# Four graph layers on one core: the attention weights of three stages turned by transposing DMAs

## The chip, the cores and the metric

One core of a Trainium2 chip runs the whole kernel in one launch. The metric is device time in microseconds. The core's engines are PE (matmuls and transposes), PEld (its weight loads), DVE, ACT, POOL and SP; SP and POOL issue the DMAs.

## The reference

1250 nodes with 768 features each pass four blocks; each block is `x = layernorm(x + layer(x))`. Layer 0 aggregates messages with a softmax per channel and has a two-layer perceptron. Layers 1 to 3 each hold two graph attention (GAT) layers. A GAT layer, cut to what matters:

```python
h = (x @ W).reshape(N, heads, d_out)
e = leaky_relu(as_n[src] + ad_n[dst], 0.2)
ex = exp(e - segment_max(e, dst)[dst])
alpha = ex / segment_sum(ex, dst)[dst]
out = segment_sum(alpha[:, :, None] * h[src], dst)
```

The stages of this case are three of the six GAT layers: `t1a` (layer 1, first GAT: 4 heads of 512 channels), `t1b` (layer 1, second: 1 head of 768) and `t3b` (layer 3, second: 1 head of 768, the last stage).

## The kernel before, in words

**Dense attention.** The kernel works on a dense 1280 x 1280 matrix of (destination, source) per head, ten row tiles of 128 destinations (T = 10, NP = 1280). A **unit** `u` is one head and one row tile; t1a has U = 40, t1b and t3b have 10. A row of logarithms of edge counts (`logc`, the mask row: 128 x 1280 f32, 640 KB, from DRAM) keeps out what is no edge.

**One unit, in class `Attention` (L657).** DVE: `upper` (L858) makes the logits, `greatest` (L868) adds the mask row and takes the row's peak. ACT: `exps` (L802) takes the exponential and the row's sum. The sums over sources need the weights with the source on the partitions, so PE turns the unit's 128 x 1280 f32 weights in ten 128 x 128 transposes into PSUM (`turn`, L745), in three groups of 4, 4 and 2. ACT casts each group to f16 (`highs`, L818, tile `pt_hi`), DVE subtracts to get the low half (`low`, L877, `pt_lo`), and PE's `sums` (L768 to L770) multiply: for each of ten source tiles high x high, high x low and low x high of the f16 halves of the features. In t1a a unit has one chunk of 512 columns, in t1b and t3b two of 512 and 256. DVE's `invert` and `finish` (L902) scale the result. The other three stages (t2a, t2b, t3a) use f32 weights and one matmul per source tile (L766); the change leaves them as they are.

**What is doubled.** The logit tile and `pt_hi`, `pt_lo` have two slots (`u % 2`); mask rows have a ring of 3 (t1a) or 4 (t1b, t3b). PE turns one unit ahead of the sums: its list in a step is `turn(u + 1)`, `sums(u)`, then other work of the stage.

**The order of the work.** Each stage is a block in which every engine has its own list, written out by hand, and semaphores join them. What the lists hold beside a unit's own work:

- t1a (L1825 to L2106): PE also turns the finished row of unit s - 1 (`turn_row`, L1917) and multiplies that of unit s - 2 with the next layer's weights (`products`, L1934 to L1936); ACT and DVE take an ELU (L1969, L2022, L2024), halve the projection's weights (L1992, L2083) and add the products up (L2043). DVE starts a step `s` with `low(s + 1)`, `upper(s + 2)`, `greatest(s + 2)`.
- t1b (L2124 to L2296): DVE starts step `u` with `low(u + 1)`, adds a bias row (L2267), then `upper`, `greatest`, then `chain(u)`, which finishes the unit and takes the layernorm's statistics (L1291), and, for u < 6, halves block `u` of the next projection's weights (`v_weights`, L1068 and L1072, which raises `w_split`). Normalising and projecting lag by five units.
- t3b (L2813 to L2888): DVE does `chain(u - 1)`, the bias row (L2876), `upper(u + 2)`, `greatest(u + 2)`, then `low(u + 1)`. At the end SP stores the ten rows.

**SP's list.** In t1a: three mask rows, four weight blocks, then `load_unit(u)` for every unit, which loads the mask row of unit u + 3 once unit `u`'s slot is free (plus rows of the next head at some units). In t3b the same without weights, then the stores. In t1b, `row_and_weights` loads row `u` of x (384 KB) and block `u` of the projection's weights (384 KB); the weights have two slots, so from block 2 on SP waits first:

```python
if k >= self.natural:
    sp.wait_ge(self.w_split, k - self.natural + 1)
```

(L1034, with `natural` = 2.) Its loop in t1b is `row_and_weights(u + 2)`, then `load_unit(u)`, after `row_and_weights(0)`, `row_and_weights(1)` and one mask row.

Of the kernel before, what the change touches and what calls it, by code (L numbers as in the profile page):

```python
# [13 lines left out]
P = 128  # L14
# [8 lines left out]
def bass_gnn_kernel(nc: bass.Bass, ins, out: bass.AP):  # L23
# [10 lines left out]
    with root:  # L34
# [622 lines left out]
        class Attention:  # L657


            def __init__(self, room, name, H, C, scores, logc_rows, bias_d, loops=True, ring=3, fifths=2, row_buffers=2,  # L660
                         after=None):
                self.name, self.H, self.C, self.U = name, H, C, H * T
# [28 lines left out]
                self.summed, self.acc_free = sem(f"{name}_summed"), sem(f"{name}_acc_free")  # L691
                self.inverted = sem(f"{name}_inverted")
                self.semaphores = in_use[first:]


            def enter(self, ctx, part_hi, part_lo, put, residual=None, staging=None):
                self.part_hi, self.part_lo, self.put, self.residual = part_hi, part_lo, put, residual
                name, H, C = self.name, self.H, self.C
                if self.fifths == 2:
                    self.fifth_rows.append(sb(ctx, f"{name}_s_row_fifth", [P, NP], F32)[:])  # L700
                if self.ring == 4:
                    self.logc.append(sb(ctx, f"{name}_logc", [P, NP], F32)[:])
                self.inv = sb(ctx, f"{name}_inv", [P, 2], F32)
                self.pt_hi = sb(ctx, f"{name}_pt_hi", [P, 2, T, P], F16 if part_lo else F32)
                self.pt_lo = sb(ctx, f"{name}_pt_lo", [P, 2, T, P], F16) if part_lo else None
                self.bias = sb(ctx, f"{name}_bias", [P, H * C], F32)
                self.taken = self.split if part_lo else self.high
                if self.scaled_rows:
                    self.staging.append(self.fifth_rows[-1][0:H] if staging is None else staging)

            def acc(self, u, c):
                a, z = self.chunks[c]
                b = ACC0 + (u % 2 if self.NC == 1 else c)
                return bank(b, z - a)


# [4 lines left out]
            def spread(self, pe, g, saved):  # L721
# [3 lines left out]
                if g == 0 and self.after:  # L725
                    pe.wait_ge(self.after.taken, NG * self.after.U)
                for k in range(ka, kz):
# [9 lines left out]
            def turn(self, pe, u):  # L737
                if u >= self.U:
                    return
# [8 lines left out]
            def sums(self, pe, u, chunks=None, groups=range(NG)):  # L748
# [3 lines left out]
                for c in range(self.NC) if chunks is None else chunks:  # L752
# [6 lines left out]
                    for g in groups:  # L759
                        ka, kz = GROUPS[g]  # L760
                        if c == 0:
                            pe.wait_ge(self.taken, NG * u + g + 1)
                        for k in range(ka, kz):
                            first, last = k == 0, k == T - 1
# [46 lines left out]
            def highs(self, act, u):  # L811
                if u >= self.U:
                    return
                if u >= 2:
                    act.wait_ge(self.summed, self.NC * (u - 1))
# [12 lines left out]
            def first_upper(self, v, c):  # L828
                a, z = CHUNKS[c]
                if c == 0:  # L830
                    v.wait_ge(self.d_scaled, 1)
                    if self.after:
                        v.wait_ge(self.after.turned, NG * (self.after.U - 1))
                v.wait_ge(self.fifth_up, c + 1)
# [7 lines left out]
            def upper(self, v, u):  # L842
# [9 lines left out]
                if u == 1:  # L852
                    v.wait_ge(self.d_scaled, 2)
                    if self.after:
                        v.wait_ge(self.after.turned, NG * self.after.U)
                if u >= 2:
                    v.wait_ge(self.turned, NG * (u - 1))
                v.scalar_tensor_tensor(out=self.logit[:, u % 2], in0=self.s_row[:, r], scalar=self.d_most[:, h, i:i + 1],  # L858
# [13 lines left out]
            def low(self, v, u):  # L872
                if u >= self.U:
                    return
                for g, (ka, kz) in enumerate(GROUPS):
# [74 lines left out]
            def load_more(self, sp):  # L950
                for u in range(3, self.ring):
                    self.load_logc(sp, u)


# [866 lines left out]

        t1a = Attention(room, "t1a", H1, C1, scores1, logc_d, ins["L1_gnn_b1"], row_buffers=1)
        t1b = Attention(room, "t1b", 1, D, scores2, logc_d, ins["L1_gnn_b2"], ring=4, after=t1a)

        def wide_attention_then_gat_in(att, nxt):  # L1825
# [5 lines left out]
            with ExitStack() as ctx:  # L1831
# [51 lines left out]
                with nc.Block() as block:  # L1883
                    @block.sync
                    def _(sp):
# [3 lines left out]
                        for u in range(U):  # L1889
                            att.load_unit(sp, u)  # L1890
                        nxt.load_logs(sp)

# [231 lines left out]
        def normed_attention_then_gat_in(att, nxt):  # L2124
            with ExitStack() as ctx:
# [18 lines left out]
                with nc.Block() as block:  # L2144
                    @block.sync
                    def _(sp):
# [9 lines left out]
                        att.load_more(sp)  # L2156
                        for u in range(T):
                            row_and_weights(u + 2)
                            att.load_unit(sp, u)
                        nxt.load_logs(sp)  # L2160
# [504 lines left out]

        t3b = Attention(room, "t3b", 1, D, sc5, bare_d, ins["L3_gnn_b2"], loops=False, ring=4, after=t3a)

# [145 lines left out]
        def last_attention(att):  # L2813
            with ExitStack() as ctx:
# [4 lines left out]
                with nc.Block() as block:  # L2819
                    @block.sync  # L2820
                    def _(sp):
# [6 lines left out]
                        for u in range(T):  # L2828
                            att.load_unit(sp, u)
                        for i in range(T):  # L2830
                            store(i)
# [89 lines left out]
```

## Time and profile before

| | |
|---|---|
| median of 3 runs | 2484.74 us (2483.19 to 2488.52) |
| profiled execution | 2489.09 us, span of its trace 2487.2 us |
| PE busy | 2321.4 us, 93% of the span |
| DVE busy | 1647.8 us, 66% |
| ACT busy | 998.6 us, 40% |
| t1a | its first transposes at 752.5 us, its last sums about 1225 |
| t1b | first transposes at 1245.6, sums until about 1372, projection until 1395 and beyond |
| t3b | first transposes at 2370.5, last sums about 2480, end 2487.2 |

The profiled execution is one run of the program, and times in the trace count from its first instruction. The span lies 1.9 us below the time of that execution. Busy time of PE is counted from modelled ends of overlapping matmuls, so the start-to-start distance of matmuls, not their length, tells the rate.

### The profile page before, as it was taken

The page shows a single profiled execution, that of the slowest core. Times are in us where ns is not written, and L with a number is a line of the kernel's source. Part 1 is how long each engine was busy: PE and PEld are TensorE (multiplying, and loading weights), DVE is VectorE, ACT ScalarE, POOL GpSimd, SP SyncE. Part 2 cuts the span into 40 slices and gives each one's busy share as a digit, 9 for nine tenths or more (in the row PEclk, how much of TensorE's full clock was granted, in tenths as well). Part 3 has the DMA queues.
Part 4 walks back from the last instruction along what each step waited for, and adds up shares of the span by engine and source line. Part 5 has one row for each costly group of instructions (what it writes and reads, how often), then busy time and mean ns, then how long its engine had stood idle before and what let it go on. Part 6 is the DMA issues. An engine that isn't in the chain of part 4 may idle for free. (4 is left out here: it accounts for less than half of the span.)

```text
span 2487.2 us, 37832 instructions
## 1 busy us (share of the span) xinstructions
PE 2321.4 (93%) x14612; PEld 1542.6 (62%) x14612; DVE 1647.8 (66%) x3265; ACT 998.6 (40%) x1817; POOL 43.5 (2%) x90
## 2 busy tenths in 40 slices
PE   5799979999998999999898999988999899999998
PEld 2244435655445555555555689978665699997655
DVE  7876545335447677778888477656443579995387
ACT  1533352332114333333332266556321467774231
POOL 0000000000000000000000000000000000000000
PEclk8999989999999999999999999998999999999999
DMA  2111143111003222221042055325100256661021
GB/s 87 45 45 66 46 141 119 48 37 62 17 1 145 88 83 87 67 99 54 32 161 79 1 177 193 117 95 187 33 33 1 93 202 232 225 210 64 33 100 43
DMA packets 59924, 226.81 MB, mean 91 GB/s; under 512 B 7319, under 2 KB 9883, under 8 KB 59626
## 3 DMA queue, kind: packets, MB, share of 16 engines
q1 hardware_dynamic: 55258, 204.06, 23.7%
q0 software_dynamic: 4496, 20.40, 2.6%
q8 instruction: 116, 1.90, 0.3%
q14 instruction: 54, 0.44, 0.1%
HBM read 202.72 MB, written 21.72 MB: 90 GB/s over the span
## 5 line engine op out<-in xcount | busy, mean ns | idle before, releaser
L802 ACT ACTIVATE room_logit<-room_logit,room_peak 128x1280 f32<-128x1280 f32 x200 | 272.6, 1363 | 271.8 <-DVE room_peak L868 270.1
L745 PE MATMUL ps<-ident,room_logit 128*128 128x128 f32 x2000 | 267.4, 283 | 48.0 <-ACT room_logit L802 27.6
L868 DVE CUSTOM_DVE_ANT_0 room_logit<-room_logit,room_logc 128x1280 f32<-128x1280 f32 x186 | 276.3, 1485 | 13.7 <-PEq L54 3.5
L745 PEld LDWEIGHTS ps<-ident,room_logit 128*128 128x128 f32 x2000 | 230.8, 145 | 68.8 <-ACT room_logit L802 42.9
L858 DVE SCALAR_TENSOR_TENSOR room_logit<-room_s_row,room_d_most,room_s_row_fifth 128x1280 f32<-128x1280 f32 x134 | 207.1, 1546 | 9.9 <-PE ps L745 6.8
L766 PE MATMUL ps<-feat,t3a_pt_hi 128*128 128x128 f32 x1600 | 193.7, 277 | 0.1
L766 PEld LDWEIGHTS ps<-feat,t3a_pt_hi 128*128 128x128 f32 x1600 | 187.1, 194 | 0.5 <-issue 0.3
L768 PE MATMUL ps<-slots,t1a_pt_hi 128*128 128x512 f16 x400 | 152.2, 381 | 0.0
L769 PE MATMUL ps<-slots,t1a_pt_hi 128*128 128x512 f16 x400 | 152.1, 380 | 0.0
L770 PE MATMUL ps<-slots,t1a_pt_lo 128*128 128x512 f16 x400 | 152.1, 380 | 0.0
L766 PE MATMUL ps<-feat,t2a_pt_hi 128*128 128x192 f32 x800 | 137.4, 327 | 0.0
L818 ACT ACTIVATE t3a_pt_hi<-ps 128x512 f32<-128x512 f32 (+1 forms) x240 | 109.1, 526 | 60.5 <-PE ps L745 60.5
L358 PE MATMUL ps<-hot_src,hot_dst 128*128 128x512 f16 (+1 forms) x588 | 120.4, 356 | 12.5 <-DVE hot_src L251 12.5
L766 PEld LDWEIGHTS ps<-feat,t2a_pt_hi 128*128 128x128 f32 x800 | 129.7, 191 | 0.0
L251 DVE TENSOR_SCALAR hot_src<-iota,edge_cols 128x1280 f16<-128x1280 f16 x196 | 107.1, 547 | 0.0
L358 PEld LDWEIGHTS ps<-hot_src,hot_dst 128*128 128x128 f16 x588 | 50.5, 100 | 79.5 <-DVE hot_src L251 42.9
L818 ACT ACTIVATE t1a_pt_hi<-ps 128x512 f16<-128x512 f32 (+1 forms) x120 | 54.5, 525 | 111.2 <-PE ps L745 111.1
L387 PE MATMUL ps<-sm_hi,count_t 128*128 128x512 f16 x300 | 83.0, 386 | 16.2 <-DVE sm_lo L272 14.1
L877 DVE TENSOR_TENSOR t1a_pt_lo<-ps,t1a_pt_hi 128x512 f16<-128x512 f32 (+1 forms) x120 | 64.9, 596 | 28.4 <-ACT t1a_pt_hi L818 28.4
L387 PE MATMUL ps<-sm_lo,count_t 128*128 128x512 f16 x300 | 82.5, 384 | 0.0
L1758 DVE SCALAR_TENSOR_TENSOR slots<-ps,slots 128x512 f16<-128x512 f32 x40 | 27.7, 692 | 77.4 <-ACT slots L1674 77.4
L1593 PE MATMUL ps<-slots 128*128 128x512 f16 (+1 forms) x240 | 78.2, 326 | 0.0
(367 smaller groups left out, 4945.2 us busy)
## 6 DMA issues: line engine op xcount, KB each, us to landing
room_logc<-logc_d SPq DMA_DIRECT2D x98, 640.0 KB, 3.9
room_logc<-bare_d SPq DMA_DIRECT2D x88, 640.0 KB, 4.0
slots<-in_L_gnn_W_dram SPq DMA_DIRECT2D x42, 256.0 KB, 3.0
room_s_row<-src_rows_d SPq DMA_DIRECT2D x14, 640.0 KB, 5.2
bare_d<-logs SPq DMA_DIRECT2D x10, 640.0 KB, 2.9
logc_d<-logs SPq DMA_DIRECT2D x10, 640.0 KB, 4.2
t2a_logc<-logc_d SPq DMA_DIRECT2D x10, 640.0 KB, 3.9
slots<-in_L_gnn_W_dram SPq DMA_DIRECT2D x12, 384.0 KB, 3.6
```

What stands on the lines that cost most here:

```text
L251: v.tensor_scalar(hot_src[:, k], iota[:], edge_cols[:, bass.ds(t + (k + G * P), 1)], None, ALU.is_equal).then_inc(hot_ready, 1)
L358: mm = pe.matmul(ps[:, a:z], hot_dst[:, k], hot_src[:, k, a:z], start=first and k == 0, stop=False, skip_group_check=True)
L387: mm = pe.matmul(ps[:, OUT0 * BANK + a:OUT0 * BANK + z], count_t[:, i, k], half[:, k, a:z], start=(k == 0 and h == 0), stop=(k == T - 1 an ...
L745: mm = pe.transpose(ps[:, k * P:(k + 1) * P], self.logit[:, u % 2, k * P:(k + 1) * P], ident[:])
L766: mm = pe.matmul(into, self.pt_hi[:, r, k], self.part_hi(k, h, a, z), start=first, stop=last)
L768: pe.matmul(into, self.pt_hi[:, r, k], self.part_hi(k, h, a, z), start=first, stop=False)
L769: pe.matmul(into, self.pt_hi[:, r, k], self.part_lo(k, h, a, z), start=False, stop=False)
L770: mm = pe.matmul(into, self.pt_lo[:, r, k], self.part_hi(k, h, a, z), start=False, stop=last)
L802: act.activation(self.logit[:, u % 2], self.logit[:, u % 2], ACT.Exp, bias=self.peak[:, u % 2:u % 2 + 1], scale=-1.0, accum_out=self.denom ...
L818: act.activation(self.pt_hi[:, u % 2, ka:kz].rearrange("p k n -> p (k n)"), ps[:, ka * P:kz * P], ACT.Copy).then_inc(self.high, 1)
L858: v.scalar_tensor_tensor(out=self.logit[:, u % 2], in0=self.s_row[:, r], scalar=self.d_most[:, h, i:i + 1], in1=self.fifth_rows[h % self.f ...
L868: v.tensor_tensor_reduce(self.logit[:, u % 2], self.logit[:, u % 2], self.logc[slot], -1.0, -NO_EDGE / 10, ALU.add, ALU.min, self.peak[:, ...
```

## The change

In the three stages (`crossed=True`) the weights aren't turned on PE. ACT casts the whole unit of 128 x 1280 as it stands to f16 (`p_hi`), DVE subtracts to get the low half (`p_lo`), and SP turns each half with one transposing DMA from SBUF to SBUF into `pt_hi` and `pt_lo` (new function `cross`). `p_hi` and `p_lo` have one slot each, so the next cast waits for the DMA that reads it (`hi_in`), and the next subtraction likewise (`lo_in`). PE's `sums` wait for both DMAs. A logit slot comes free when the low half is made (`split`). In t1b SP's loop becomes `load_unit(u)`, `cross(u)`, `row_and_weights(u + 2)`.

```diff
@@ -658,7 +658,9 @@
             def __init__(self, room, name, H, C, scores, logc_rows, bias_d, loops=True, ring=3, fifths=2, row_buffers=2,
-                         after=None):
+                         after=None, crossed=False):
+
+                self.crossed = crossed
                 self.name, self.H, self.C, self.U = name, H, C, H * T
@@ -690,6 +692,7 @@
                 self.summed, self.acc_free = sem(f"{name}_summed"), sem(f"{name}_acc_free")
                 self.inverted = sem(f"{name}_inverted")
+                self.hi_in, self.lo_in = sem(f"{name}_hi_in"), sem(f"{name}_lo_in")
                 self.semaphores = in_use[first:]
@@ -705,6 +708,9 @@
                 self.bias = sb(ctx, f"{name}_bias", [P, H * C], F32)
                 self.taken = self.split if part_lo else self.high
+                if self.crossed:
+                    self.p_hi = sb(ctx, f"{name}_p_hi", [P, NP], F16)
+                    self.p_lo = sb(ctx, f"{name}_p_lo", [P, NP], F16)
                 if self.scaled_rows:
@@ -712,6 +718,10 @@
                 b = ACC0 + (u % 2 if self.NC == 1 else c)
                 return bank(b, z - a)
+
+
+            def logit_free(self, u):
+                return (self.split, u + 1) if self.crossed else (self.turned, NG * (u + 1))
@@ -723,7 +733,10 @@
                     pe.wait_ge(*saved(kz))
                 if g == 0 and self.after:
-                    pe.wait_ge(self.after.taken, NG * self.after.U)
+                    if self.after.crossed:
+                        pe.wait_ge(self.after.row_ready, NG)
+                    else:
+                        pe.wait_ge(self.after.taken, NG * self.after.U)
                 for k in range(ka, kz):
@@ -735,7 +748,7 @@
             def turn(self, pe, u):
-                if u >= self.U:
+                if u >= self.U or self.crossed:
                     return
@@ -758,8 +771,11 @@
                     for g in groups:
                         ka, kz = GROUPS[g]
-                        if c == 0:
+                        if c == 0 and not self.crossed:
                             pe.wait_ge(self.taken, NG * u + g + 1)
+                        elif c == 0 and g == 0:
+                            pe.wait_ge(self.hi_in, 16 * (u + 1))
+                            pe.wait_ge(self.lo_in, 16 * (u + 1))
                         for k in range(ka, kz):
@@ -811,6 +827,13 @@
                 if u >= self.U:
                     return
+                if self.crossed:
+                    act.wait_ge(self.expd, u + 1)
+                    if u:
+                        act.wait_ge(self.split, u)
+                        act.wait_ge(self.hi_in, 16 * u)
+                    act.activation(self.p_hi[:], self.logit[:, u % 2], ACT.Copy).then_inc(self.high, 1)
+                    return
                 if u >= 2:
@@ -830,7 +853,7 @@
                     v.wait_ge(self.d_scaled, 1)
                     if self.after:
-                        v.wait_ge(self.after.turned, NG * (self.after.U - 1))
+                        v.wait_ge(*self.after.logit_free(self.after.U - 2))
                 v.wait_ge(self.fifth_up, c + 1)
@@ -852,9 +875,9 @@
                     v.wait_ge(self.d_scaled, 2)
                     if self.after:
-                        v.wait_ge(self.after.turned, NG * self.after.U)
+                        v.wait_ge(*self.after.logit_free(self.after.U - 1))
                 if u >= 2:
-                    v.wait_ge(self.turned, NG * (u - 1))
+                    v.wait_ge(*self.logit_free(u - 2))
                 v.scalar_tensor_tensor(out=self.logit[:, u % 2], in0=self.s_row[:, r], scalar=self.d_most[:, h, i:i + 1],
@@ -871,6 +894,13 @@
             def low(self, v, u):
                 if u >= self.U:
+                    return
+                if self.crossed:
+                    v.wait_ge(self.high, u + 1)
+                    if u:
+                        v.wait_ge(self.lo_in, 16 * u)
+                    v.tensor_tensor(self.p_lo[:], self.logit[:, u % 2], self.p_hi[:], ALU.subtract
+                                    ).then_inc(self.split, 1)
                     return
@@ -950,6 +980,14 @@
                 for u in range(3, self.ring):
                     self.load_logc(sp, u)
+
+            def cross(self, sp, u):
+                if u >= 2:
+                    sp.wait_ge(self.summed, self.NC * (u - 1))
+                sp.wait_ge(self.high, u + 1)
+                sp.dma_start_transpose(out=self.pt_hi[:, u % 2], in_=self.p_hi[:]).then_inc(self.hi_in, 16)
+                sp.wait_ge(self.split, u + 1)
+                sp.dma_start_transpose(out=self.pt_lo[:, u % 2], in_=self.p_lo[:]).then_inc(self.lo_in, 16)
@@ -1819,8 +1857,8 @@
-        t1a = Attention(room, "t1a", H1, C1, scores1, logc_d, ins["L1_gnn_b1"], row_buffers=1)
-        t1b = Attention(room, "t1b", 1, D, scores2, logc_d, ins["L1_gnn_b2"], ring=4, after=t1a)
+        t1a = Attention(room, "t1a", H1, C1, scores1, logc_d, ins["L1_gnn_b1"], row_buffers=1, crossed=True)
+        t1b = Attention(room, "t1b", 1, D, scores2, logc_d, ins["L1_gnn_b2"], ring=4, after=t1a, crossed=True)
@@ -1888,6 +1926,7 @@
                         for u in range(U):
                             att.load_unit(sp, u)
+                            att.cross(sp, u)
                         nxt.load_logs(sp)
@@ -2155,8 +2194,9 @@
                         att.load_more(sp)
                         for u in range(T):
+                            att.load_unit(sp, u)
+                            att.cross(sp, u)
                             row_and_weights(u + 2)
-                            att.load_unit(sp, u)
                         nxt.load_logs(sp)
@@ -2663,7 +2703,7 @@
         f_hi, f_lo = feat5[:, :, 0:D], feat5[:, :, D:2 * D]
-        t3b = Attention(room, "t3b", 1, D, sc5, bare_d, ins["L3_gnn_b2"], loops=False, ring=4, after=t3a)
+        t3b = Attention(room, "t3b", 1, D, sc5, bare_d, ins["L3_gnn_b2"], loops=False, ring=4, after=t3a, crossed=True)
@@ -2827,6 +2867,7 @@
                         for u in range(T):
                             att.load_unit(sp, u)
+                            att.cross(sp, u)
                         for i in range(T):
                             store(i)
                         sp.wait_ge(out_stored, 16 * T)
```

## Rows read from the trace of the kernel before

**Rows 1.** The page, part 1: busy time and share of the span, all engines.
```profile
PE 2321.4 (93%) x14612; PEld 1542.6 (62%) x14612; DVE 1647.8 (66%) x3265; ACT 998.6 (40%) x1817; POOL 43.5 (2%) x90
```

**Rows 2.** Windows, columns PE, PEld, DVE, ACT, POOL, clock, DMA; t1a, t1b, t3b.
```profile
760.00:1225.00 465.00, 464.08 (x2631) 264.79 (x2630) 347.64 (x553) 168.35 (x292) 7.50 (x14) 1.00 0.22 76
1250.00:1322.00 72.00, 65.58 (x421) 41.49 (x418) 66.83 (x189) 22.64 (x46) 0.00 (x0) 1.00 0.44 165
...
2373.00:2470.00 97.00, 97.00 (x628) 62.35 (x627) 81.28 (x179) 28.61 (x61) 0.00 (x0) 1.00 0.23 81
```

**Rows 3.** Timeline of PE in t1a: start, length, line, operation; about one unit.
```profile
902.70 0.60 PE L1917 MATMUL ps<-ident,g_y 128*128 128x128 f32 x4
...
907.04 1.25 PE L745 MATMUL ps<-ident,room_logit 128*128 128x128 f32 x10
908.13 0.38 PE L768 MATMUL ps<-slots,t1a_pt_hi 128*128 128x512 f16 x1
...
914.61 0.60 PE L1917 MATMUL ps<-ident,g_y 128*128 128x128 f32 x4
```

**Rows 4.** The chain of waits that ended last, in t3b: start, length, work.
```profile
2394.44 1.09 PE ps L745 x10
2405.28 1.09 PE ps L745 x10
```

**Rows 5.** Timeline of DVE in t1b, steps 0 and 1.
```profile
1264.27 0.95 DVE L1072 SCALAR_TENSOR_TENSOR l2a_w_lo<-l2a_w_in,l2a_w_hi 128x768 f16<-128x768 f32 x1
1265.14 1.61 DVE L877 TENSOR_TENSOR t1b_pt_lo<-ps,t1b_pt_hi 128x512 f16<-128x512 f32 x3
...
1272.80 1.02 DVE L1291 BATCH_NORM_STATS2 n_stats<-x 128x6 f32<-128x384 f32 x2
...
1277.33 1.61 DVE L877 TENSOR_TENSOR t1b_pt_lo<-ps,t1b_pt_hi 128x512 f16<-128x512 f32 x3
```

**Rows 6.** Timeline of SP's DMA issues in t1b.
```profile
1247.36 0.52 SPq L916 DMA_DIRECT2D t1b_logc<-logc_d  x1
...
1265.24 0.33 SPq L1039 DMA_DIRECT2D l2a_w_in<-in_L_gnn_W_dram  x1
```

**Rows 7.** Timeline of DVE in t1a: the subtraction of a unit, and the next logits.
```profile
908.37 1.62 DVE L877 TENSOR_TENSOR t1a_pt_lo<-ps,t1a_pt_hi 128x512 f16<-128x512 f32 x3 [0.70 <-ACT t1a_pt_hi L818]
909.90 1.54 DVE L858 SCALAR_TENSOR_TENSOR room_logit<-room_s_row,room_d_most,room_s_row_fifth 128x1280 f32<-128x1280 f32 x1
```

**Rows 8.** DMA view of 52 to 55 us: queue's packets, MB, share; an issue.
```profile
q1 hardware_dynamic: 160, 0.07, 7.9%
...
logc_d<-logs SPq DMA_DIRECT2D x1, 64.0 KB, 1.5
```

**Rows 9.** DMA: GB/s in 40 slices of 740:762, windows of t1b, an issue's landing.
```profile
GB/s 0 0 0 0 0 0 0 0 0 0 0 102 84 298 372 447 391 424 432 423 406 432 411 387 454 397 384 413 436 397 419 397 417 438 400 438 400 438 318 0
...
1245.00:1250.00 5.00, 4.25 (x15) 2.73 (x16) 2.77 (x5) 1.47 (x3) 2.65 (x5) 0.50 0.68 205
1250.00:1255.00 5.00, 5.00 (x25) 2.25 (x23) 3.62 (x5) 1.46 (x2) 0.00 (x0) 1.00 0.99 366
...
1265.00:1270.00 5.00, 5.00 (x37) 3.37 (x35) 4.86 (x7) 0.00 (x0) 0.00 (x0) 1.00 0.73 266
...
t1b_logc<-logc_d SPq DMA_DIRECT2D x1, 640.0 KB, 12.3
```

**Rows 10.** Timelines of PE and SP: the starts of t1a and t3b.
```profile
759.09 0.63 PE L768 MATMUL ps<-slots,t1a_pt_hi 128*128 128x512 f16 x1
...
762.00 0.38 PE L769 MATMUL ps<-slots,t1a_pt_hi 128*128 128x512 f16 x1
...
2370.48 0.32 SPq L916 DMA_DIRECT2D t3b_logc<-bare_d  x1
...
2372.58 0.39 PE L768 MATMUL ps<-out,t3b_pt_hi 128*128 128x512 f16 x1 [0.76 <-DVE t3b_pt_lo L877]
```

**Rows 11.** Timeline of DVE in t3b: the subtraction of a unit.
```profile
2400.40 1.61 DVE L877 TENSOR_TENSOR t3b_pt_lo<-ps,t3b_pt_hi 128x512 f16<-128x512 f32 x3
```

## The prediction, made before the changed kernel was run

> **What bounds the kernel now.** I read the engines' shares first: PE is busy 93% of the span [rows 1]. A share says nothing of a stage, so the windows of the three changed stages come next [rows 2]. In t1a (40 units) PE is busy 464.1 of 465 us, and DVE and ACT have room (348 and 168). In t3b (10 units) PE is busy all of 97 us and DVE 81. In the first 72 us of t1b (10 units) it is the other way round: DVE 66.8, PE 65.6. PE's timeline then shows what a unit of t1a is [rows 3]: the ten transposes of L745 hold PE from 907.04 to 908.13, **1.09 us**, in a unit of 11.91 (902.70 to 914.61). The chain of waits shows the same 1.09 in the units of t3b, 10.84 apart [rows 4]. In t1b DVE's timeline gives a step of 12.19 us (1265.14 to 1277.33), each with the half of a projection weight (L1072) at its end [rows 5]. SP's timeline shows who hangs on that half [rows 6]: SP waits for it, and issues the next weight load at 1265.24, when L1072 has just ended at 1265.22.
>
> My time is summed against the profiled execution (2489.09 us, span 2487.2) and moved to the median of the three runs, 2484.74, which is 4.35 lower. About 0.2% (5 us) is what a measurement can tell from no change.
>
> **Removed.** 60 units lose their ten transposes on PE. They are worth 1.09 us where PE sets the end: in t1a, in t3b, and in the last two units of t1b, where the projection's products run beside them. The three casts of ACT become one, and so do DVE's three subtractions: 1.62 us for three [rows 7], and one over 1280 f32 costs about what L858 does, 1.54. In t1a and t3b both lie beside PE; in t1b DVE gains 0.1 us a unit.
>
> **Added: two transposing DMAs a unit, 320 KB each.** The trace has none, so I bound one. Cut into runs of 256 B (128 f16 columns) it is 1280 pieces. The nearest row moves 160 small packets in 7.9% of 16 engines over 3 us: 23.7 ns each [rows 8]; 1280 of them over 16 engines hold the ring **1.9 us**. That load lands 1.5 us after issue and holds the ring 0.24, so landing adds 1.3. From below, a plain copy of 320 KB at 400 GB/s (a busy slice of [rows 9]) holds it 0.8. From above, pieces of 16 elements (32 B) are 10,240: 15.2 us a DMA. I take 1.9, since 256 B is nearest in size to that row's packets; then `low` to data is 0.4 (issue) + 1.9 + 1.3 = 3.6 us.
>
> The Trainium skill ("VectorE: DVE Perf Modes", The three transpose paths) puts 128x128 at 1309 ns by the DMA crossbar and 390 ns by TensorE, and sends a transpose to TensorE where PSUM will do. By that, ten blocks in turn would be 13.1 us a half, an estimate, and the kernel, worked as in rival B, some 3550 us. The trace has all ten on PE at 1.09.
>
> **t1a.** `low` of the next unit ends at 909.9 now [rows 7]; its sums begin a unit after 908.13, at 919. 3.6 us fit, and hi, lo and one mask row of 640 KB (1.7 us) hold the ring 5.5 us of 10.8. So 38 units give 1.09: **-41.4**. The first unit pays: its DMAs queue on SP's ring behind the loads that fill it until 761.4 (where the last busy slice ends [rows 9]); then 1.9 + 1.9 + 1.3, so sums begin at 766.5, not 759.09 [rows 10]: **+7.4**. The third unit has less cover, as the first two come late: about **+2**. Sum -32.
>
> **t3b.** DVE does `low` late: it ends 7.6 us after the sums of two units before (2394.4 [rows 4] to 2402.0 [rows 11]). With 3.6 behind it, two units take 7.6 + 3.6 + 9.75 (a unit's sums), 10.48 each where 10.84 stands: 8 x -0.36 = -2.9; one more turn, -1.1. At the start 1.7 MB of loads at 366 GB/s (4.6 us) stand ahead, then 5.1: sums 9.7 us after 2370.48, where they now begin after 2.1 [rows 10]: +7.6. PE then begins at the lower clock, as after the idle stretch ahead of t1b (granted clock 0.50, 1.2 GHz, in 1245 to 1250 [rows 9]); at 759.09 seven matmuls so take 2.91 us where 1.5 is usual, until 762.00 [rows 10]: +1.5. Sum **+5**.
>
> **t1b, where I expect the time to be lost.** SP's list is now: mask row of unit u + 4, `cross(u)`, then `row_and_weights(u+2)`. That last one waits for a weight's half (`w_split`), which DVE makes at the end of its step u. `cross(u+1)` is queued behind it. So for units 1 to 4 (weights 2 to 5) the DMAs leave only when DVE ends the step before, though `low` ended long ago, and this closes a ring that was open: sums, finish, weight half, SP, DMA, sums. From the end E of a step: weight and mask loads ahead in the ring, 1.05 MB at 266 / 0.73 = 364 GB/s [rows 9], with their issue 3.2; hi and lo 3.8; landing 1.3: data at E + 8.3. Sums 9.7, and 1.5 for the lower clock: E + 19.5. The last finish 0.6, and from the statistics to the end of the step 4.5 (1272.80 to 1277.33 [rows 5]): **E + 24.6, where 12.19 stands**. Four steps: +49.6. Before them the start: loads on SP's and POOL's rings fill the engines (99% busy in 1250 to 1255), and the mask row issued at 1247.36 [rows 6] landed only 12.3 us later, 1259.7 [rows 9]. The new order puts another mask row in front and an x row behind: about 1260.2. Then 5.1: sums at 1265.3, done at 1276.5 with the lower clock, step ended at 1281.6, not 1265.2: +16.4. Back come 2.2 (two turns) and 0.6 on DVE. Sum **+63**.
>
> Other edits I cost at nothing. t3b's stores now wait on SP for the last `cross`, a step before the last row is normed, and only the last store has no cover in either order. Logit slots come free at `split` where they did at `turned`; DVE does `low` ahead of that `upper` in program order anyway.
>
> Sum: -32 + 63 + 5 = **+36**: 2525, on the median's footing **2521**. With 0.8 us a DMA it is -35 + 52 - 1 = +16 (2501); with pieces of 128 B (3.8 us) -27 + 82 + 17 = +72 (2557).
>
> **Rivals.** A, the forecast: 0.68.
>
> B, transposing is slow by itself: pieces of 32 to 64 B hold the ring 7.6 to 15.2 us, and the ring paces every unit at 2 x 7.6 + 1.7 = 16.9 to 32.1 us. t1a +200 to +808, t1b +146 to +290, t3b +75 to +213, and the starts: 2930 to 3800. For it: each output row gathers from 128 partitions. Against: the operation is one DMA with whole rows at both ends. It decides from 4.6 us a DMA, where the ring overtakes t1a's 10.8. 0.18.
>
> C, not slower: the transposing DMAs are not held by the loads queued ahead of them. Its place is t1b's steps and the three starts. Then t1b's data come at E + 5.9 and a step is 22.2 (at 0.8 us a DMA: 3.7 and 20); starts cost about 4 each. At 1.9 us: t1a -37, t1b +40, t3b +2, 2490; at 0.8: -38, +31, -4, 2473. It decides where the first `hi` of t1b lands: by 1253, against 1263. For it: no row shows a transposing DMA in the ring. Against: the 12.3 us of the mask row, which had four loads ahead of it on SP's ring and takes 1.7 alone [rows 9]. 0.14: 0.08 faster, 0.05 the same.
>
> The Trainium skill ("DMA: Bandwidth & Descriptors", Queues, rings and completion order) says that on each DMA engine a queue's descriptors are consumed in ring order. By that rule C fails; the 12.3 us agree.
>
> **Numbers.** The likeliest case gives 2521; its own range is 2501 to 2557. The range goes down to 2478 (most of C) and up to 2600 (some 4.8 us a DMA), and leaves out B and C's best, 0.2. Faster by over 0.2%: 0.08; within: 0.05; slower: 0.87.
>
> **What would show it.** Right: no L745 in the three stages; t1a's unit at 10.8; in t1b four DVE steps of 23 to 27 us with PE idle before each unit's sums, and transposing DMAs issued right after a weight load; t3b's unit at 10.5. Wrong: t1b's steps still near 12, or t1a's unit over 11.9 with the transposing DMAs ending its waits.

## The result, and the profile after

The changed kernel takes **2518.27 us** (median of 4 runs, 2516.49 to 2524.57) where the kernel before, run beside it, took 2485.64 (2483.19 to 2488.52): a ratio of 1.0128, 95% interval 1.0116 to 1.0140, so 1.3% slower. The profiled execution took 2516.49 us, its span is 2514.4, 27.2 more than before.

I cut the span at events that both traces have: SP's first load of a stage, and PE's first sum of t2a.

| stretch, us | before | after | difference | forecast |
|---|---|---|---|---|
| start to t1a | 745.47 | 742.35 | -3.1 (unchanged work) | 0 |
| t1a | 500.10 | 463.10 | -37.0 | -32 |
| t1b, to the first sum of t2a | 201.27 | 268.06 | +66.8 | +63 |
| t2a to t3b | 923.64 | 920.05 | -3.6 (unchanged work) | 0 |
| t3b to the end | 116.72 | 120.84 | +4.1 | +5 |

Unchanged stretches differ by 3 to 4 us between these two traces; over the runs further down that start t3b with the same load, t2a to t3b takes 919.7 to 926.2. A difference of a few us in one stage of one trace is therefore no finding by itself. The page of the changed kernel, parts 1, 3 and 5 (compare [rows 1]; the queue of part 3 moved 204.06 MB before, at 23.7%):

```profile
PE 2256.5 (90%) x14012; PEld 1470.3 (58%) x14012; DVE 1636.8 (65%) x3145; ACT 991.1 (39%) x1697; POOL 43.4 (2%) x90
...
q1 hardware_dynamic: 212698, 243.40, 32.2%
...
L784 PE MATMUL ps<-slots,t1a_pt_hi 128*128 128x512 f16 x400 | 152.3, 381 | 15.0 <-DMA t1a_pt_lo<-t1a_p_lo 15.0
...
L784 PE MATMUL ps<-acc,t1b_pt_hi 128*128 128x512 f16 (+1 forms) x200 | 70.0, 350 | 79.9 <-DMA t1b_pt_lo<-t1b_p_lo 79.8
```

PE lost 600 instructions (the ten transposes of 60 units) and 65 us of work, and yet the span grew. The last two rows say where: before its sums PE stood idle 15.0 us for the transposed low half in all 40 units of t1a, and 79.8 us in the 10 units of t1b.

**t1a works as meant.** SP's timeline of the changed kernel: the first pair of the stage, and a unit in its midst.

```profile
753.86 2.35 SPq L988 DMA_TRANSPOSE t1a_pt_hi<-t1a_p_hi  x1
756.26 1.62 SPq L990 DMA_TRANSPOSE t1a_pt_lo<-t1a_p_lo  x1
...
904.83 1.64 SPq L988 DMA_TRANSPOSE t1a_pt_hi<-t1a_p_hi  x1
908.18 1.33 SPq L990 DMA_TRANSPOSE t1a_pt_lo<-t1a_p_lo  x1
911.28 0.32 SPq L946 DMA_DIRECT2D room_logc<-logc_d  x1
915.65 1.35 SPq L988 DMA_TRANSPOSE t1a_pt_hi<-t1a_p_hi  x1
918.99 1.33 SPq L990 DMA_TRANSPOSE t1a_pt_lo<-t1a_p_lo  x1
```

From one low half to the next are 10.81 us (908.18 to 918.99): the 11.91 of [rows 3] less the 1.09. Only the start costs something. PE's timeline there (compare [rows 10]):

```profile
760.07 0.58 PE L784 MATMUL ps<-slots,t1a_pt_hi 128*128 128x512 f16 x1 [14.05 <-DMA t1a_pt_lo<-t1a_p_lo]
```

That is 17.7 us after the stage's first load, where it was 13.6: +4.1.

**t1b loses it.** SP's timeline of the changed kernel, from the stage's first load into its third step (compare [rows 6]):

```profile
1205.45 0.33 SPq L2189 DMA_DIRECT2D x<-x_spill  x1
...
1208.98 9.58 SPq L988 DMA_TRANSPOSE t1b_pt_hi<-t1b_p_hi  x1
1218.60 3.27 SPq L990 DMA_TRANSPOSE t1b_pt_lo<-t1b_p_lo  x1
...
1241.08 0.33 SPq L1077 DMA_DIRECT2D l2a_w_in<-in_L_gnn_W_dram  x1
1241.45 0.43 SPq L946 DMA_DIRECT2D room_logc<-logc_d  x1
1241.93 2.42 SPq L988 DMA_TRANSPOSE t1b_pt_hi<-t1b_p_hi  x1
1244.39 3.42 SPq L990 DMA_TRANSPOSE t1b_pt_lo<-t1b_p_lo  x1
...
1267.76 0.33 SPq L1077 DMA_DIRECT2D l2a_w_in<-in_L_gnn_W_dram  x1
```

And DVE's and PE's timelines of the same step (compare [rows 5]; L1110 is the weight's half, L932 the finish):

```profile
1240.10 0.95 DVE L1110 SCALAR_TENSOR_TENSOR l2a_w_lo<-l2a_w_in,l2a_w_hi 128x768 f16<-128x768 f32 x1
...
1262.60 0.48 DVE L932 SCALAR_TENSOR_TENSOR x<-ps,t1b_inv,x 128x256 f32<-128x256 f32 x1 [2.43 <-PE ps L786]
1263.12 1.02 DVE L1329 BATCH_NORM_STATS2 n_stats<-x 128x6 f32<-128x384 f32 x2
...
1266.78 0.95 DVE L1110 SCALAR_TENSOR_TENSOR l2a_w_lo<-l2a_w_in,l2a_w_hi 128x768 f16<-128x768 f32 x1
```

```profile
1250.08 0.59 PE L784 MATMUL ps<-acc,t1b_pt_hi 128*128 128x512 f16 x1 [14.21 <-DMA t1b_pt_lo<-t1b_p_lo]
```

SP's own waits, 1195 to 1345 us of the changed kernel, then 1240 to 1345 of the kernel before:

```profile
SPq L1077 <- DVE l2a_w_lo L1110: 75.5, 4, 19.5
```

```profile
SPq L1039 <- DVE l2a_w_lo L1072: 47.8, 4, 16.7
```

SP stood on the four halves before the change too; then no data that PE needed next stood behind that wait. Read the changed kernel as a ring. The weight's half ends at 1241.05, and SP, which stood on it, issues at once: weight, mask row, then the pair. PE gets its data at 1250.08, 9.0 us after the half; its sums last until 1262.6; finish, statistics and the next half follow, and SP moves again at 1267.76. The halves of the five steps start at 1240.10, 1266.78, 1291.91, 1317.88 and 1342.89: 25.7 us a step on average where it was 12.19 [rows 5], four times, is +54.0. The start adds 15.95 (the first half comes 34.65 us after the stage's first load, where it came after 18.70). The stage as a whole lost some 3 us less than these two together.

The sums of this step take 12.5 us instead of 9.7, and the windows of the changed kernel show why (columns: PE, PEld, DVE, ACT, POOL busy, granted clock, DMA share, GB/s):

```profile
1250.00:1255.00 5.00, 4.92 (x12) 1.75 (x13) 4.62 (x4) 0.94 (x2) 0.00 (x0) 0.50 0.07 30
1255.00:1260.00 5.00, 5.00 (x28) 2.59 (x26) 2.02 (x8) 1.46 (x2) 0.00 (x0) 0.97 0.00 0
```

After its 14.2 us of idling PE runs 5 us at the lower of its two clocks (0.50 of full speed, 1.2 GHz): matmuls of 512 columns start every 0.43 us, and every 0.22 after 1255.45. (The 28 matmuls of the second row can't be set against the 12 of the first, as some of them are narrower.) The next three steps have the same with sums of 11.3, 12.7 and 11.5 us.

**t3b** is paced by the late low half, after a late start (first sums 9.2 us after the stage's first load, where it was 2.1). The chain of waits that ended last, its DMA pieces in t3b:

```profile
2421.54 3.38 DMA t3b_pt_lo<-t3b_p_lo
...
2442.44 3.37 DMA t3b_pt_lo<-t3b_p_lo
...
2463.33 3.34 DMA t3b_pt_lo<-t3b_p_lo
...
2484.19 3.34 DMA t3b_pt_lo<-t3b_p_lo
```

Every second unit's low DMA is on the chain, 20.9 us apart, so 10.45 us a unit.

### The profile page after: what moved, and what is told of

Read it like the earlier page. It is cut to its first block and busy times, and to the rows that moved or that the text cites. A ratio compares the mean times of both kernels' runs of the same rounds, so it can differ in the third digit from the quotient of the medians.

```text
span 2514.4 us, 36573 instructions
## 1 busy us (share of the span) xinstructions
PE 2256.5 (90%) x14012; PEld 1470.3 (58%) x14012; DVE 1636.8 (65%) x3145; ACT 991.1 (39%) x1697; POOL 43.4 (2%) x90
## 5 line engine op out<-in xcount | busy, mean ns | idle before, releaser
L758 PE MATMUL ps<-ident,room_logit 128*128 128x128 f32 x1400 | 184.5, 280 | 28.8 <-ACT room_logit L818 19.3
L758 PEld LDWEIGHTS ps<-ident,room_logit 128*128 128x128 f32 x1400 | 157.4, 143 | 45.4 <-ACT room_logit L818 32.2
L784 PE MATMUL ps<-acc,t1b_pt_hi 128*128 128x512 f16 (+1 forms) x200 | 70.0, 350 | 79.9 <-DMA t1b_pt_lo<-t1b_p_lo 79.8
L841 ACT ACTIVATE t3a_pt_hi<-ps 128x512 f32<-128x512 f32 (+1 forms) x240 | 109.0, 527 | 60.4 <-PE ps L758 60.4
L358 PE MATMUL ps<-hot_src,hot_dst 128*128 128x512 f16 (+1 forms) x588 | 121.0, 358 | 12.5 <-DVE hot_src L251 12.5
L1340 ACT ACTIVATE n_root<-n_var 128x2 f32<-128x2 f32 x40 | 8.1, 203 | 192.4 <-DVE n_var L1335 192.4
L784 PE MATMUL ps<-out,t3b_pt_hi 128*128 128x512 f16 (+1 forms) x200 | 65.8, 329 | 16.3 <-DMA t3b_pt_lo<-t3b_p_lo 15.9
```

Of the source, the lines that this page charges most:

```text
L358: mm = pe.matmul(ps[:, a:z], hot_dst[:, k], hot_src[:, k, a:z], start=first and k == 0, stop=False, skip_group_check=True)
L758: mm = pe.transpose(ps[:, k * P:(k + 1) * P], self.logit[:, u % 2, k * P:(k + 1) * P], ident[:])
L784: pe.matmul(into, self.pt_hi[:, r, k], self.part_hi(k, h, a, z), start=first, stop=False)
L841: act.activation(self.pt_hi[:, u % 2, ka:kz].rearrange("p k n -> p (k n)"), ps[:, ka * P:kz * P], ACT.Copy).then_inc(self.high, 1)
```

## The experiments

Each ratio is to the kernel before, run on the same chip (medians of 2487.12 to 2488.22 us). The diffs are against the changed kernel (2518.27 us) unless another parent is named.

### Which stage: t1b's transposes back on PE

```diff
-        t1b = Attention(room, "t1b", 1, D, scores2, logc_d, ins["L1_gnn_b2"], ring=4, after=t1a, crossed=True)
+        t1b = Attention(room, "t1b", 1, D, scores2, logc_d, ins["L1_gnn_b2"], ring=4, after=t1a)
...
                         for u in range(T):
-                            att.load_unit(sp, u)
-                            att.cross(sp, u)
                             row_and_weights(u + 2)
+                            att.load_unit(sp, u)
```

> t1b goes back to PE's ten transposes and to SP's old order, t1a and t3b keep the transposing DMAs. Theory A (all the loss sits in t1b, from the order of SP's list): t1b's stretch is 1124.9 us again from its first load to t3b's first, where the changed kernel takes 1188.1, so 63 us less than the changed kernel: 2455 us, 0.988 of the kernel before; t1a stays at 463 and t3b at 121. Rival R2 (a transposing DMA is dear wherever loads run beside it, in t1a and t3b too): t1a or t3b keep a loss of their own and the kernel is not under 2475.

Measured: 2456.07 us (2455.85 to 2456.26), ratio 0.9877 (0.9861 to 0.9893). t1b up to the first sum of t2a takes 201.95 us again (before: 201.27), t1a 462.6, t3b 121.8. More than all of the kernel's loss was in t1b. R2 falls by the kernel's time, which is under 2475; t3b alone keeps the small loss that R2 also names, and it is taken up below. What this run does not show is which part of t1b.

### Which part of t1b: three kernels around SP's wait

The order alone, all bytes still on SP's ring:

```diff
                             att.load_unit(sp, u)
                             att.cross(sp, u)
-                            row_and_weights(u + 2)
+                            if u:
+                                row_and_weights(u + 1)
```

> t1b keeps its transposing DMAs; on SP's list the residual row and the projection weight of a unit are moved from ahead of the next unit's pair of transposes to behind it, so that no pair stands behind the wait for a weight's half. All bytes stay on SP's ring. Theory A (SP's wait closes the ring): the four steps of 25 to 27 us fall to 12 to 13, 50 us less: 2468 us (0.993); the late first unit (16 us) stays. Rival R2 (the transposing DMA itself, or the 1.0 MB of loads in front of it in the ring, makes the steps long): steps stay over 18 us and the kernel over 2495.

Measured: 2467.77 us (2464.65 to 2471.95), ratio 0.9929 (0.9913 to 0.9946). Its SP timeline:

```profile
1240.79 0.33 SPq L1077 DMA_DIRECT2D l2a_w_in<-in_L_gnn_W_dram  x1
1241.17 0.43 SPq L946 DMA_DIRECT2D room_logc<-logc_d  x1
1241.71 1.93 SPq L988 DMA_TRANSPOSE t1b_pt_hi<-t1b_p_hi  x1
1243.68 2.94 SPq L990 DMA_TRANSPOSE t1b_pt_lo<-t1b_p_lo  x1
...
1252.86 0.33 SPq L1077 DMA_DIRECT2D l2a_w_in<-in_L_gnn_W_dram  x1
```

The four steps take 12.1, 14.0, 12.1 and 13.4 us. My expectation put the reason a little wrong: a pair still stands behind the wait for a half (1241.71 comes right after 1240.79), but it is the pair of the unit after the next one, which has a whole step to land. The wait was moved to where it has cover, not removed. R2, as this run put it (steps over 18 us), falls: the pair and the loads ahead of it in the ring are all still there.

The bytes or the wait? GpSimd issues the weight loads of units 2 to 5, once with SP's wait kept in its place, once without:

```diff
-                            if u < lin.KT:
+                            if lin.natural <= u < lin.KT:
+                                sp.wait_ge(lin.w_split, u - lin.natural + 1)
+                            elif u < lin.KT:
                                 lin.sp_weights(sp, ins["L2_gnn_W1"], u)
...
                             pool.dma_start(rows[:, k], over_partitions(ins[f"L2_gnn_{key}"])).then_inc(rows_in, 16)
+                        for k in range(lin.natural, lin.KT):
+                            lin.sp_weights(pool, ins["L2_gnn_W1"], k)
```

```diff
-                            if lin.natural <= u < lin.KT:
-                                sp.wait_ge(lin.w_split, u - lin.natural + 1)
-                            elif u < lin.KT:
+                            if u < min(lin.KT, lin.natural):
                                 lin.sp_weights(sp, ins["L2_gnn_W1"], u)
```

> SP waits for the weight's half in the same place as in the changed kernel, but no longer issues the weight load of units 2 to 5: GpSimd does, on its own ring and its own semaphores. So the wait stays in front of the pair of transposes and the 640 KB of bytes leave SP's ring. Theory A (the wait): the steps stay long, the bytes in the ring being worth 1.7 us a step of the 12.5 lost: steps of 23 to 26 us, kernel 2508 to 2520 us. Rival R3 (the weight's bytes ahead in SP's ring are what holds the transposes): steps fall under 17 us and the kernel under 2490.

> As the run in which GpSimd issues the weight loads of units 2 to 5, and SP's wait for the weight's half is gone too (GpSimd waits in its place). The two differ in this one wait. Theory A (the wait): steps of 12 to 13 us, kernel 2465 to 2472 us. Rival R3 (the bytes, not the wait): no difference between the two, the weight loads still share the 16 DMA engines.

A weight is 384 KB, not the 640 that the first of these says (a mask row has 640). Measured: with the wait **2524.24 us** (2518.58 to 2527.18; 1.0148, 1.0127 to 1.0169), without it **2469.49** (2465.92 to 2470.12; 0.9926, 0.9909 to 0.9942). SP's timelines, first with the wait, then without:

```profile
1244.69 0.32 SPq L946 DMA_DIRECT2D room_logc<-logc_d  x1
1245.06 2.10 SPq L988 DMA_TRANSPOSE t1b_pt_hi<-t1b_p_hi  x1
1247.20 3.16 SPq L990 DMA_TRANSPOSE t1b_pt_lo<-t1b_p_lo  x1
...
1269.26 0.32 SPq L946 DMA_DIRECT2D room_logc<-logc_d  x1
```

```profile
1244.49 1.33 SPq L988 DMA_TRANSPOSE t1b_pt_hi<-t1b_p_hi  x1
1247.30 1.82 SPq L990 DMA_TRANSPOSE t1b_pt_lo<-t1b_p_lo  x1
...
1256.54 1.33 SPq L988 DMA_TRANSPOSE t1b_pt_hi<-t1b_p_hi  x1
1259.37 1.88 SPq L990 DMA_TRANSPOSE t1b_pt_lo<-t1b_p_lo  x1
```

With the wait, t1b up to t2a takes 268.6 us as in the changed kernel (268.05), and its steps are 25.4 us on average. That the weights' bytes left SP's ring bought nothing that can be seen: the run came out 4 us over the upper end that I had given, and its interval overlaps that of the changed kernel. Without the wait the steps are 12.07. The two kernels move the same bytes from the same queues and differ in one wait on SP: 55 us. R3 falls.

### The late start of t1b

On the kernel with the rows and weights behind the pair, the first pair goes ahead of most loads:

```diff
                         row_and_weights(0)
+                        att.cross(sp, 0)
                         row_and_weights(1)
                         att.load_more(sp)
                         for u in range(T):
                             att.load_unit(sp, u)
-                            att.cross(sp, u)
                             if u:
+                                att.cross(sp, u)
                                 row_and_weights(u + 1)
```

> The run with the residual row and weight moved behind the next pair of transposes (2468 us), and besides that t1b's first pair is issued after one residual row and one weight (1.3 MB) instead of after six loads (3.8 MB). Theory A (the late first unit is the pair queued on SP's ring behind loads): 2.5 MB less at 364 GB/s, 7 us earlier: first sums 11 to 12 us after the stage's first load instead of 18.6, kernel 2461 us. Rival R5 (GpSimd's loads or the full DMA engines hold the pair, wherever it stands on SP's ring): no gain, 2466 to 2469.

The sizes there are too large: rows and weights have 384 KB, so 0.8 MB stand ahead instead of 2.8, and 2.0 MB less is 5.6 us at the same rate. Measured: first sums 15.4 us after the stage's first load instead of 19.2 in its parent, t1b up to t2a 211.3 instead of 217.1, the kernel **2464.96** (2463.90 to 2472.78; 0.9907, 0.9892 to 0.9922). By the intervals this isn't told apart from the parent; by the stage it is some 4 to 6 us. Half of what was expected is missing, and R5 remained for it, so GpSimd's five loads were held back as well:

```diff
                     def _(pool):
+                        pool.wait_ge(att.lo_in, 16)
                         att.pool_rows(pool)
```

> The run with t1b's first pair ahead of most loads (2465 us), and GpSimd's five row loads (2.0 MB) now wait until that pair has landed. Theory R5, as the last run left it (the other half of the late start is GpSimd's 2.0 MB, which fill the DMA engines beside the pair): first sums 10 to 12 us after the stage's first load instead of 15.4, kernel 2460 to 2462 us, if no row that they bring comes late. Against it (the pair is slow at the start for another reason): first sums stay at 15, kernel 2465 or more.

Measured: **2462.70** (2461.34 to 2465.74; 0.9907, 0.9890 to 0.9923). SP's timeline at the start of t1b:

```profile
1206.77 2.01 SPq L988 DMA_TRANSPOSE t1b_pt_hi<-t1b_p_hi  x1
1208.82 1.59 SPq L990 DMA_TRANSPOSE t1b_pt_lo<-t1b_p_lo  x1
...
1213.10 9.49 SPq L988 DMA_TRANSPOSE t1b_pt_hi<-t1b_p_hi  x1
1222.64 5.31 SPq L990 DMA_TRANSPOSE t1b_pt_lo<-t1b_p_lo  x1
```

PE's first sums come 7.1 us after the first load (1212.6), earlier than expected: GpSimd's loads did hold the pair, as R5 has it, though they come on another queue than SP's. But the second pair now takes the place of the first: it stands behind the loads that were put off, its issue lasts 9.49 us, and the first step is 17.7 us (halves at 1229.20 and 1246.94). Of the 8 us gained at the start, 6 go there, and t1b up to t2a takes 209.4. About 5 MB have to move at the start of this stage, and this last edit mostly chose which unit waits for them.

### t3b: the low half earlier

```diff
                             chain(u - 1)
+                            att.low(v, u + 1)
                             bias_row(u)
                             att.upper(v, u + 2)
                             att.greatest(v, u + 2)
-                            att.low(v, u + 1)
                             close(u - 1)
```

> Only t3b's DVE order changes: `low` of the next unit is done right after the finish and the statistics of the last, ahead of the bias row, `upper` and the greatest logit, instead of behind them. Theory A (in t3b the late `low` with 3.5 us from it to the landed data sets the unit, 10.45 us apart in the changed kernel): units fall to PE's own 9.75 to 9.9 us, some 5 us in all, and PE's waits for the transposed low half (15.9 us, 5 waits) shrink to the first one; kernel 2513 us against 2518. Rival R4 (SP's issue and the ring pace t3b): units stay at 10.4 and the waits stay.

Measured: 2516.53 us (2513.26 to 2519.92), 1.0112 (1.0096 to 1.0127): by the time alone nothing is shown. The trace shows the step: from the first to the last sum of t3b 100.3 us where the changed kernel needs 104.0, units 9.9 apart, and the waits of t3b, here of this kernel:

```profile
PE ps L784 <- DMA t3b_pt_lo<-t3b_p_lo: 12.1, 1, 12.1
```

and of the changed kernel:

```profile
PE ps L784 <- DMA t3b_pt_lo<-t3b_p_lo: 15.9, 5, 11.9
```

The four inner waits are gone, as theory A has it; they were worth 4 us, not 5, and R4 falls.

### What one transposing DMA costs

t1a gets a third one a unit, into a tile that nobody reads:

```diff
                 sp.dma_start_transpose(out=self.pt_lo[:, u % 2], in_=self.p_lo[:]).then_inc(self.lo_in, 16)
+                if self.spare_in:
+                    if u:
+                        sp.wait_ge(self.spare_in, 16 * u)
+                    sp.dma_start_transpose(out=self.spare[:], in_=self.p_hi[:]).then_inc(self.spare_in, 16)
```

> t1a gets a third transposing DMA a unit: after the pair, p_hi is transposed once more into a tile that nobody reads, and ScalarE's next cast waits until it has been read. It measures what one such DMA holds of the ring, and whether the ring has room. Theory A: one holds the 16 engines 1.94 us (the hardware queue's share of 800 to 1180 us rose from 18.8% to 54.5% with 70 of them), so three and a mask row are 7.5 of a unit's 10.8 us: the share rises to about 73%, t1a's unit stays 10.8 us, kernel 2516 to 2522 us. Rival B (transposing DMAs are near their limit in t1a and its gain is about to be lost): t1a's unit goes over 11.5 us, kernel over 2545.

Measured: 2520.27 us (2516.23 to 2523.77; 1.0135, 1.0115 to 1.0155), the unit still 10.81 us. The DMA view of 800 to 1180 us (packets, MB, share of 16 engines), this kernel, then the changed one, then the one before:

```profile
q1 hardware_dynamic: 142936, 60.49, 73.6%
```

```profile
q1 hardware_dynamic: 96886, 48.98, 54.5%
```

```profile
q1 hardware_dynamic: 5328, 24.25, 18.8%
```

In 380 us are 35 units. The third DMA adds 19.1% of 380, 72.6 us, or **2.07 us** of all 16 engines each by the time of its packets, 11.51 MB (0.33 each) and 46,050 packets, some 1316 each of 250 bytes. The prediction's pieces of 256 B and its 1.9 us, also a time of packets, fit this. The prediction's rival B, which took 7.6 us or more, falls. The ring has room for a third: t1a's unit did not grow.

The time of packets is not time on the clock. While one of these DMAs runs in the changed kernel, the share stands at 1.17 (906.20 to 907.20), so packets on one engine overlap, and one DMA occupies the engines for about 1.7 us (909.3 to 911.05). By bytes it moves 214 GB/s in that microsecond; the plain load of a mask row reaches 420 (913.50 to 914.00). The Trainium skill ("Advanced Engine Details and Errata", X-Bar Transpose (TRN2)) expects 350 to 400 GB/s of a transposing DMA, as fast as regular DMAs; in this trace it has 214, about half of the plain load beside it, and the measurement decides.

### A version that beats both

All edits for t1b and t3b on the changed kernel, but without holding GpSimd's loads back; then t1b on PE with the two edits of t3b; then t1a's DMAs alone, t1b and t3b as before.

The second edit of t3b, its first pair ahead of the extra mask row, was not run by itself:

```diff
+                        att.cross(sp, 0)
                         att.load_more(sp)
                         for u in range(T):
                             att.load_unit(sp, u)
-                            att.cross(sp, u)
+                            if u:
+                                att.cross(sp, u)
```

> All three edits together on the changed kernel: t1b's rows and weights behind the pair, t1b's first pair ahead of most loads, t3b's `low` early, and t3b's first pair ahead of its extra mask row. Theory A: 2468 - 7 - 5 - 1.5 = 2454 us, 0.987 of the kernel before. The rivals leave out what their edits should bring (R4: 2459; R5: 2461).

> The kernel with t1b's transposes back on PE (2456 us), with the two edits of t3b. Theory A: 2456 - 5 - 1.5 = 2449.5 us, 0.985 of the kernel before, 4 to 5 us under the version that keeps t1b on DMAs, because t1b's first unit has no transposing DMA behind its loads. Rival R4: 2455.

> t1b and t3b both transpose on PE again; only t1a keeps the DMAs. Theory A: the part worth keeping is t1a. t3b cost 4 us in the changed kernel, so against the run with t1a and t3b (2456 us) this gives 2452 us, 0.986 of the kernel before, and 1 to 2 us more than the version with t3b's two edits (2450.6): level with it within what can be told apart. Rival: t3b's DMAs are worth their ten turns after all, and this comes out at 2460 or more.

| kernel | us | range | ratio to before | 95% interval |
|---|---|---|---|---|
| edits of t1b and t3b, DMAs in three stages | 2460.42 | 2458.41 to 2461.35 | 0.9889 | 0.9874 to 0.9904 |
| DMAs in t1a and t3b, edits of t3b | 2450.58 | 2449.23 to 2453.78 | 0.9849 | 0.9835 to 0.9862 |
| DMAs in t1a alone | 2452.30 | 2448.57 to 2453.83 | 0.9856 | 0.9839 to 0.9872 |

The first missed by 6 us. Its trace has most of the gains in their stages: t1b up to t2a takes 210.5 us (217.1 with the order alone), PE's wait before t3b's first sum is 9.75 us (12.13), and from that sum to the end are 109.0 (111.7). That is 11.7 of the 13.5 us expected. What is longer than in the trace with the order alone is work that no edit touches: 1.5 us before t1a, and 5.9 from t2a's first sum to PE's wait ahead of t3b (923.0 against 917.0). So by the trace the edits gained nearly what was expected and unchanged stretches took part of it back; such stretches differ that much between other traces here too, and their cause stays open. The second and the third can't be told apart: with its edits t3b's DMAs are worth at most a few us; without its edits the stage is some 2 to 5 us longer than on PE (120.84 and 121.8, against 116.72 and 118.4 in the run with t1a alone). The change pays in t1a and nowhere else for certain, and t1a alone is the simplest kernel that has the gain, 1.4% under the kernel before and 2.6% under the changed one.

## Why the prediction held, and where its terms were off

The forecast was 2521, and 2518 came out: the likeliest case, and in the place that it named, SP's list in t1b. Its sum of +36 stands against +33.9 in the three stages (-37.0 + 66.8 + 4.1) and +32.6 by the medians. That it comes so near is in part luck: t1a gained 5 us more than forecast and t1b lost 4 more, and the two cancel. Point by point:

- **t1a's unit, 10.8:** 10.81 measured. The sum of the stage missed by 5: the start was put at +7.4 and is +4.1 (first sums 17.7 us after the first load, against 13.6), and the +2 of the third unit isn't in the trace, whose waits in t1a are 14.05 us for the first unit and under 1 for one other. Half of the start's miss is a load that the forecast had ahead of the pair: the loads up to 761.4 [rows 9] hold five mask rows, and SP issues the fifth behind the pair (757.92, at L946). At the some 410 GB/s of those slices its 640 KB are 1.6 us, an estimate.
- **The DMA:** 1.9 us of the ring was forecast from the small packets of [rows 8], 2.07 is measured; `low` to data 3.6, and 3.4 from SP's issue to landing. The parts of this 3.6 were wrong: issue was put at 0.4, but in t1a the engines begin to move only 1.2 us after SP starts the issue (908.18 to 909.35), are busy for 1.7 us, and the data count as landed 0.5 later. The longer issue and the shorter rest cancel.
- **t1b's steps, E + 24.6:** 25.7 measured, +54.0 instead of +49.6 over four. The four steps took 26.7, 25.1, 26.0 and 25.0, all inside the 23 to 27 that the forecast names as its sign. The data come 8.2 to 9.0 after E, not 8.3, and the sums take 12.5, 11.3, 12.7 and 11.5, 12.0 on average, not 9.7 + 1.5: the term for the lower clock was taken from the seven matmuls of t1a's start [rows 10], but here PE stays at 0.50 for 3 us in two steps and for 5 in the other two. That is 0.8 of the 1.1 that a step is longer than forecast.
- **t1b's start, +16.4:** 15.95 measured. The first high half was issued at 1208.98 and landed 13.8 us later, at 1222.8. Rival C gave 1253 on the clock of the kernel before, the forecast 1263; the stage starts 40.1 us earlier here, so these are 1212.9 and 1222.9. C falls. The runs on the late start show what held that half: taking 2.0 MB of SP's own loads from ahead of it brought the first sums 3.8 us forward, holding back GpSimd's 2.0 MB another 8.2. The order in SP's ring is one part, the load from the other queue the larger, with the two edits made in this order. By the queue rule that the prediction cites from the Trainium skill ("DMA: Bandwidth & Descriptors", Queues, rings and completion order) C had to fall, and the trace agrees with it as far as SP's own loads go.
- **t3b, +5, 10.48 a unit:** +4.1 and 10.45, for the reason given; moving `low` took the inner waits away. The first sums were forecast 9.7 us after the first load and came after 9.2.
- **Rival B** falls with 2.07 us a DMA. So does the estimate of 13.1 us a half that was worked out from the Trainium skill ("VectorE: DVE Perf Modes", The three transpose paths) by taking ten blocks in turn: ten blocks of one DMA land in 3.4 us.

Not tried: the second slot for `p_hi` and `p_lo`. In t1b ScalarE's cast waits 52.0 us for the DMA that reads the only slot, but the cast stands behind the same ring of waits, and the run without SP's wait had steps of 12.07 us with the one slot left as it is.

## What to carry to other kernels

SP issues its DMAs in program order, so here a wait of its list was passed on to all that stood behind it: when an engine's work is moved to a queue, read which waits stand ahead of it there and which engine releases them. If that engine needs the moved work to get there, a step turns from overlapped into a chain, here from 12 us to 26; moving each load and its wait one step later in SP's list gave most of the step back (12.1 to 14.0 us), for no byte less. And price each stage by itself: the same edit was worth -37 us where PE was the bound, and +67 where DVE was and a queue closed the ring.

## What the runs showed of the hardware that wasn't expected

- SP is busy 1.33 us with the issue of one transposing DMA of 128 x 1280 f16, where a plain load of 640 KB takes 0.32 (908.18 and 911.28 in t1a's timeline).
- Behind loads that are still on their way SP is held in the issue of a transposing DMA: 9.58 us at 1208.98, 9.49 in the run with GpSimd's loads held back, against the 1.33. In that time it issues nothing else. The prediction let the transfers queue but not SP.
- While a transposing DMA runs in t1a, the 16 engines move 214 GB/s (906.20 to 907.20); under the plain load of a mask row they reach 420 (913.50 to 914.00).
